# Transformer block on one core: attention input work by pairs of batches instead of all four at once

## The edit

The projections, the rotary step, the splits and the packing run once for batches 0 and 1 (`h = 0`) and once for batches 2 and 3 (`h = 1`), each over 256 tokens. TensorE does the conditional products of batches 0 to 2, the first pair's six projections, the product of batch 3, and then the second pair's projections with the scores of batch 0 and the first of batch 1 between them. One rotary unit covers two projections of a pair. The values are turned by pairs, as an entry of the scores' order. The exponentials have a ring of 11 tiles of their own, at other places of the memory in each half of the work. The projection weights are loaded ahead of the last adapter, and the output weights straight into their place. After the last batches, batch 2's normalising and splitting go from GpSimd to VectorE, and GpSimd splits the second linear's weights after the last batch's values. Filler multiplies go from (2, 3, 4) in front of and between the scores to none, and ahead of the output projection from 10 to 8.

```diff
-PROJ_BANK = (4, 5, 6, 7, 0, 1)
+PROJ_BANK = ((4, 5, 6), (0, 1, 7))
+UNITS = PROJ // 2
 ROT = 1 + GROUPS
-S_BANK = (2, 3, 4)
-ST_BANK = (5, 6, 7)
+S_BANK = (4, 5, 2)
+ST_BANK = (3, 6, 7)
 LATE = D_CHUNKS - 3
 PARTS = ("late 0", "late 1", "early")
-ORDER = [x for b in range(NB) for x in [(part, b, r) for part in PARTS for r in range(2)] + [("max", b, 0)]]
-FIRST = 11
+ORDER = [x for b in range(NB) for x in [(part, b, r) for part in PARTS for r in range(2)] + [("max", b, 0)]
...
+FIRST = 12
 ST_ORDER = [0, 4, 2, 6, 1, 5, 3, 7]
 ON = NB - 1 + GROUPS
+LOW = NB - 2 + GROUPS
...
-RING = 12
-WARM = (12, 2, 2, 3, 4, 10)
+RING = I_TILES
+WARM = (12, 2, 8)
...
-        with nc.sbuf_tensor("more1", [P, 4, T], F32) as more1:
+        with nc.sbuf_tensor("ring1", [P, RING, T], F32) as ring1:
             pass
         projw = sb("projw", [P, 2, KB, PROJ * P], F32R)
+        with nc.sbuf_tensor("raw_wow", [P, 2, KB, H], F32) as raw_wow:
+            pass
         wow = sb("wow", [P, 2, KB, H], F32R)
+        with nc.sbuf_tensor("ring0", [P, RING, T], F32) as ring0:
+            pass
         guA = sb("guA", [P, 2, KB, 4, R], F32R)
-        with nc.sbuf_tensor("more0", [P, 4, T], F32) as more0:
-            pass
         guB = sb("guB", [P, 2, IP], F32R)
...
-        places = [stage_flat[:, 0:2048], stage_flat[:, 2048:4096], raw[:, 4096:6144], raw[:, 6144:8192]]
-        adapter = [places, places[2:] + places[:2]]
+        adapter = [raw[:, 4096:6144], raw[:, 6144:8192], stage_flat[:, 0:2048], stage_flat[:, 2048:4096]]
...
-            if n < 8:
-                return slots[:, n, :]
-            return (more1 if i else more0)[:, n - 8, :]
+            return (ring1 if i else ring0)[:, s % RING, :]
+        def pair_tokens(h):
+            return slice(2 * S * h, 2 * S * h + 2 * S)
+        def proj_out(t, h):
+            return bank[PROJ_BANK[h][t // 2]][:, 2 * S * (t % 2):2 * S * (t % 2) + 2 * S]
+        def input_out(m, h):
+            return bank[2 * h + m][:, :].rearrange("p (o n) -> p o n", o=2)
...
-                    for b in range(1, NB):
-                        load_adapter(0, b)
+                    load_adapter(0, 1)
+                    load_adapter(0, 2)
                     for k in range(KB):
                         sp.dma_start(raw_proj[:, k, :], proj_w[:, PROJ * P * k:PROJ * P * (k + 1)]).then_inc(s_rawp[k], 16)
-                if i == 0:
-                    sp.wait_ge(s_condb, 2)
-                    sp.wait_ge(s_rawp[KB - 1], 16)
-                    sp.dma_start(stage_flat[:, 2048:4096], wo_w).then_inc(s_raw[0], 16)
-                if i == 0:
+                    load_adapter(0, 3)
+                    sp.dma_start(raw_wow[:, 1, :, :].rearrange("p k n -> p (k n)"), wo_w).then_inc(s_raw[0], 16)
...
+                def pack_k(h):
+                    u, at = 2 * i + h, pair_tokens(h)
+                    sp.wait_ge(s_khi, u + 1)
+                    for c in (0, 2):
+                        sp.dma_start(packed(k4[:, :, at], c), f(khi[:, at])).then_inc(s_pack[h], 16)
+                    sp.wait_ge(s_klo, u + 1)
+                    sp.dma_start(packed(k4[:, :, at], 1), slots[:, 2, at]).then_inc(s_pack[h], 16)
+                def pack_q(h, j):
+                    u, at = 2 * i + h, pair_tokens(h)
+                    sp.wait_ge(s_qhi, u * GROUPS + j + 1)
                     for c in (0, 1):
-                        sp.dma_start(packed(q4[:, :, j, :], c), f(sq[:, j, :])).then_inc(s_pack, 16)
-                    sp.wait_ge(s_qlo, i * GROUPS + j + 1)
-                    sp.dma_start(packed(q4[:, :, j, :], 2), slots[:, R_SLOT[1 + j], :]).then_inc(s_pack, 16)
+                        sp.dma_start(packed(q4[:, :, j, at], c), f(sq[:, j, at])).then_inc(s_pack[h], 16)
+                    sp.wait_ge(s_qlo, u * GROUPS + j + 1)
+                    sp.dma_start(packed(q4[:, :, j, at], 2), slots[:, R_SLOT[1 + j], at]).then_inc(s_pack[h], 16)
...
+                pack_k(0)
+                sp.wait_ge(s_q4, 2 * i + 2)
+                for j in range(GROUPS):
+                    pack_q(0, j)
+                pack_k(1)
+                pack_q(1, 0)
                 load_shift(0)
+                for j in range(1, GROUPS):
+                    pack_q(1, j)
                 load_shift(1)
...
+                def input_hi(h):
+                    at = pair_tokens(h)
+                    for m in range(2):
+                        act.wait_ge(s_cond, (2 * i + h) * 2 + m + 1)
+                        nc.scalar.activation(xc[:, 0, 2 * m:2 * m + 2, at], input_out(m, h), ACT.Copy).then_inc(s_xchi, 1)
+                def k_hi(h):
+                    at = pair_tokens(h)
+                    act.wait_ge(s_krope, 2 * i + h + 1)
+                    nc.scalar.activation(khi[:, at], slots[:, 2, at], ACT.Copy).then_inc(s_khi, 1)
+                def k_masked(h, g):
+                    at = pair_tokens(h)
+                    act.wait_ge(s_khi, 2 * i + h + 1)
+                    nc.scalar.activation(sk[:, g, at], f(khi[:, at]), ACT.Copy, scale=keyrow[:, g:g + 1]).then_inc(s_km, 1)
+                def q_hi(h, j):
+                    at = pair_tokens(h)
+                    act.wait_ge(s_rope, (2 * i + h) * GROUPS + j + 1)
+                    nc.scalar.activation(sq[:, j, at], slots[:, R_SLOT[1 + j], at], ACT.Copy).then_inc(s_qhi, 1)
+                def q_pair(h, j):
+                    act.wait_ge(s_qhi, (2 * i + h) * GROUPS + j + 1)
+                    nc.scalar.activation(sp2[:, j // 2, 2 * h:2 * h + 2, :, j % 2, :].rearrange("p b h n -> p (b h) n"),
+                                         f(sq[:, j, pair_tokens(h)]).rearrange("p (b n) -> p b n", b=4),
+                                         ACT.Copy).then_inc(s_qpair, 1)
+                def rope_hi(h):
+                    k_hi(h)
+                    for g in range(4):
+                        k_masked(h, g)
+                    for j in range(GROUPS):
+                        q_hi(h, j)
+                        q_pair(h, j)
+                    act.wait_ge(s_cos, (2 * i + h + 1) * UNITS)
+                    nc.scalar.activation(slots[:, 3, pair_tokens(h)], proj_out(PROJ - 1, h), ACT.Copy).then_inc(s_vT, 1)
+                input_hi(0)
                 if i == 0:
-                    project_hi(0)
-                    project_hi(1)
-                for k in range(KB):
-                    act.wait_ge(s_cond, i * KB + k + 1)
-                    nc.scalar.activation(xc[:, 0, k, :], bank[k][:, :], ACT.Copy).then_inc(s_xchi, 1)
-                    if i == 0 and 1 <= k < 3:
-                        project_hi(k + 1)
+                    for k in range(KB):
+                        project_hi(k)
+                rope_hi(0)
                 if i == 0:
                     resident_hi(0)
                     act.wait_ge(s_const, 16 * 4)
...
                 def evacuate(b):
                     act.wait_ge(s_vals, i * 8 + 2 * b + 2)
                     if b:
                         act.wait_ge(s_on, i * (NB - 1) + b)
...
@@ -520,11 +545,9 @@
                 attention_hi(NB - 2)
                 act.wait_ge(s_w2raw, i * 16 + 16)
                 act.wait_ge(s_ST, (i + 1) * 8 * NB)
-                for k in range(KB):
-                    nc.scalar.activation(w2[:, 0, k, :], raw_w2[:, k, :], ACT.Copy).then_inc(s_w2hi, 1)
                 b = NB - 1
                 for j in range(GROUPS):
+                    nc.scalar.activation(w2[:, 0, j, :], raw_w2[:, j, :], ACT.Copy).then_inc(s_w2hi, 1)
                     act.wait_ge(s_onlast, i * GROUPS + j + 1)
                     nc.scalar.activation(att[:, 0, j, S * b:S * b + S], nrm[:, b % 2, S * j:S * j + S],
                                          ACT.Copy).then_inc(s_ahi, 1)
...
-                    pool.wait_ge(s_condb, i * (NB - 1) + 2)
-                else:
-                    pool.wait_ge(s_cond, KB)
+                pool.wait_ge(s_cond, 4 * i + 2)
                 nc.gpsimd.memset(f(arena[:, 4096:8192]), 0.0).then_inc(s_q4, 1)
...
+                def rope_sum(h, j):
+                    x, v = slots[:, R_SLOT[1 + j], pair_tokens(h)], (2 * i + h) * UNITS + (1 + j) // 2
+                    pool.wait_ge(s_sw, v + 1)
+                    pool.wait_ge(s_cos, v + 1)
+                    at = 2 * S * ((1 + j) % 2)
+                    nc.gpsimd.tensor_tensor(x, x, slots[:, v % 2, at:at + 2 * S], ALU.add).then_inc(s_rope, 1)
+                def q_lo(h, j):
+                    x = slots[:, R_SLOT[1 + j], pair_tokens(h)]
+                    pool.wait_ge(s_qhi, (2 * i + h) * GROUPS + j + 1)
+                    nc.gpsimd.tensor_tensor(x.bitcast(F32R), x, f(sq[:, j, pair_tokens(h)]), ALU.subtract).then_inc(s_qlo, 1)
+                for h in range(2):
+                    at = pair_tokens(h)
+                    pool.wait_ge(s_khi, 2 * i + h + 1)
+                    nc.gpsimd.tensor_tensor(slots[:, 2, at].bitcast(F32R), slots[:, 2, at], f(khi[:, at]),
```

(231 more changed lines are left out.)

137 lines of the change are left out of this document (23 added, 114 removed).

## The program it belongs to

```python
x = x + attn(cond(x, cond_weight, itok_B_3_7), wq, wk, wv, wo)
x = x + ffn(cond2(x, itok_B_0_23, W, b, lora_As, lora_Bs), gate..., up..., down...)

# cond:  w = weight[adapter_ids];  einsum('bsi,boi->bso', x, w)        x is (8, 128, 512)
# attn:  q, k, v = x @ wq.T, x @ wk.T, x @ wv.T       32 query heads, 8 key/value heads of 16
#        q = q * cos + rotate_half(q) * sin;  k likewise
#        scores = q k / 4, causal;  softmax;  times v;  @ wo.T
#        (s is 128: the chunk, initial and recent masks let every causal key through)
# cond2: x @ W.T + b + 2 * (x @ A[slot]) @ B[slot]                      rank 16
# ffn:   three 4-bit linears (512 -> 1376, 1376 -> 512), each with a rank 32 term; silu(g) * u
```

## Baseline

| | before |
|---|---|
| median of 3 runs | 393.96 us (391.42 to 395.15) |
| the profiled execution, time / span | 394.77 us / 393.0 us |
| PE, PEld busy | 357.6 us (91%), 257.4 us (65%) |
| DVE, ACT, POOL busy | 225.0 us (57%), 162.5 us (41%), 152.0 us (39%) |
| chain that ended last | PE 71%, DVE 9%, POOL 7%, issue 4%, ACT 3%, DMA 3% |
| second half: conditional products, projections | from 199.5 us, from 214.0 us |
| second half: first turned scores, output projection | 240.7 us, 284.5 us |
| first half: projections, first turned scores, output projection | 27.2 us, 53.9 us, 96.6 us |
| splitting the output weights in the first half, ScalarE (L423) | 1.92 us |

### One profiled run, no edit

How to read it: one execution, slowest core, us unless ns; L and a number is a source line. 1 busy time by engine, 2 the same in 40 slices (tenths; PEclk the granted TensorE clock), 3 DMA queues, 4 the chain that set the end, 5 groups by cost and what they waited for, 6 DMA issues and landing times.

```text
span 393.0 us, 5072 instructions
## 1 busy us (share of the span) xinstructions
PE 357.6 (91%) x1836; PEld 257.4 (65%) x1836; DVE 225.0 (57%) x345; ACT 162.5 (41%) x283; POOL 152.0 (39%) x154
## 2 busy tenths in 40 slices
PE   5999868888999999998999986888899999999894
PEld 1998533222888888886899853322288888888683
DVE  0057676734555489993422667574414448999433
ACT  1256425555334457662002442545411336676200
POOL 6024956679420022332033382557943001423200
PEclk9699999988999999999999999888899999999999
DMA  7952712500217333444084271233030034333002
GB/s 213 416 215 80 280 44 64 204 1 2 92 53 268 137 131 108 157 138 162 0 267 162 82 272 51 58 108 107 3 107 2 11 150 134 135 115 127 0 0 108
DMA packets 21002, 46.80 MB, mean 119 GB/s; under 512 B 2546, under 2 KB 8562, under 8 KB 19698
## 3 DMA queue, kind: packets, MB, share of 16 engines
q1 hardware_dynamic: 18386, 45.28, 32.5%
q10 hardware_dynamic: 2592, 1.20, 1.1%
HBM read 36.37 MB, written 2.10 MB: 98 GB/s over the span
## 4 chain that ended last, share of the span: by engine, by line
PE 71%; DVE 9%; POOL 7%; issue 4%; ACT 3%; DMA 3%; SPq 1%; DVEq 0%; ACTq 0%
PE bank L1192 10%; PE bank L1193 10%; PE bank L955 6%; PE bank L924 5%; PE bank L926 5%; PE bank L925 5%; PE bank L1056 4%; PE bank L1222 3%; PE bank L1223 3%; PE bank L1043 3%; PE bank L1067 3%; PE bank L1197 3%; POOL slots L614 2%; PE bank L948 2%; DMA stage<-in_cond_w_dram 2%
## 5 line engine op out<-in xcount | busy, mean ns | idle before, releaser
L1192 PE MATMUL bank<-arena,wf 128*128 128x512 f32 x176 | 68.5, 389 | 0.0
L1193 PE MATMUL bank<-arena,wf 128*128 128x512 f32 x176 | 68.5, 389 | 0.0
L682 POOL TENSOR_TENSOR xc<-slots,xc 128x512 fp32r<-128x512 f32 x8 | 11.0, 1374 | 78.7 <-ACT xc L565 78.7
L518 ACT ACTIVATE slots<-bank 128x512 f32<-128x512 f32 x48 | 26.2, 603 | 36.8 <-PE bank L1043 36.7
L758 DVE TENSOR_REDUCE mx<-bank 128x4 f32<-128x512 f32 (+1 forms) x48 | 30.5, 677 | 17.3 <-PE bank L1006 9.7
L777 DVE RECIPROCAL nrm<-bank 128x128 f32<-128x128 f32 x32 | 28.1, 916 | 20.8 <-PE bank L1067 20.8
L548 ACT ACTIVATE wf<-stage 128x512 fp32r<-128x512 int32 x32 | 19.8, 630 | 47.5 <-PE bank L1197 40.3
L657 POOL TENSOR_SCALAR_AFFINE_SELECT slots<-slots 128x512 f32<-128x512 f32 x48 | 29.3, 634 | 25.2 <-ACT slots L518 25.1
L1193 PEld LDWEIGHTS bank<-arena,wf 128*128 128x128 f32 x176 | 33.0, 188 | 6.9
L1192 PEld LDWEIGHTS bank<-arena,wf 128*128 128x128 f32 x176 | 33.0, 188 | 6.8
L881 DVE SCALAR_TENSOR_TENSOR slots<-slots 128x512 f32<-128x512 f32 x22 | 34.6, 1573 | 0.8
(11 more groups left out here) (149 smaller groups left out, 796.0 us busy)
## 6 DMA issues: line engine op xcount, KB each, us to landing
stage<-in_gu_q_dram SPq DMA_DIRECT2D x22, 512.0 KB, 3.8
stage<-in_dn_q_dram SPq DMA_DIRECT2D x10, 512.0 KB, 3.3
raw<-in_cond_w_dram SPq DMA_DIRECT2D x4, 1024.0 KB, 8.7
arena<-arena SPq DMA_DIRECT2D x16, 256.0 KB, 2.5
stage<-in_cond_w_dram SPq DMA_DIRECT2D x3, 1024.0 KB, 8.5
arena<-slots SPq DMA_DIRECT2D x8, 256.0 KB, 2.4
stage<-in_c_w_dram SPq DMA_DIRECT2D x2, 1024.0 KB, 4.9
out_dram<-slots SPq DMA_DIRECT2D x8, 256.0 KB, 5.8
```

The source lines that it names most:

```text
L682: nc.gpsimd.tensor_tensor(hid(n, 1), slots[:, U_SLOT[n % 4], :], f(hid(n, 0)), ALU.subtract).then_inc(s_hlo, 1)
L1192: mm(ps[w][:, :], wt[:, w, k, :], xb[:, 0, k, :], start=(k == 0), stop=False)
L1193: mm(ps[w][:, :], wt[:, w, k, :], xb[:, 1, k, :], start=False, stop=(k == KB - 1))
```

## Expected

TensorE (91% busy) was taken to set the pace, so only its idle or filler time could be won: 393.96 - 4.2 (tail) - 1.2 (front) + 2.0 (first half) = 390.6 us, range 385.5 to 396.

## On the chip

The edit cost 2.1% of the run time.

The changed kernel takes 402.51 us (median of 4 runs, 401.75 to 403.5), the kernel before 394.55 us in the same comparison: a ratio of 1.0209, 95% interval 1.0134 to 1.0285. It is 2.1% slower, where the prediction forecast 390.6 us and gave 385.5 to 396 as its range.

What follows compares the result with a forecast made beforehand.

Steps and rivals of the forecast that it cites:

- the start of the first half: First half: output-weight conversion (1.92 us, ScalarE) precedes the second pair's input copy, projection weights arrive just in time; 2 us lost.
- The tail's term: Before the output projection: conversions moved behind, batch 2 on VectorE, TensorE starts earlier; 2.1 us a half, 4.2 won.
- The front of the second half: Last projections to first turned scores: interleaving leaves a chain about 16 us long, ending near 239.5 us; 1.2 us won.
- The price of narrow multiplies: Projections: 144 multiplies at about 0.12 us instead of 72 at 0.227, about 1 us more per half, hidden in the chain.
- The rival the prediction named: Second pair's rotary steps, packing and shift transfer serialise, 4 us later each half, 398 us; slower by over 1%: 0.18.

## Afterwards

### Why the prediction was wrong

- **The measured outcome.** The change made the kernel 2.1% slower (402.5 us against 394.55), and the main cause is two waits at the start of the first half: VectorE holds the first pair's input and the projection weights behind a wait for small constants, and ScalarE converts the output weights ahead of copying the second pair's input. The second half has neither. The stretch from the first conditional product to the first turned scores grew by 6.7 us in the first half (43.9 to 50.6) and by 0.3 in the second. With both orders mended, and all of the work by pairs kept, the kernel took 395.5 us, 7.0 less (6.1 by the two ratios), ratio to before 1.0055 (1.0019 to 1.0091), and the stretch was 45.1 us.
- **The step that failed: the start of the first half, put at "2 us lost".** The prediction saw the projection weights arrive just in time and the output weights' conversion in the way, and put 2.0 us on both, where 6.7 were lost. First, it looked at transfers of weights and missed the wait for small constants at the head of VectorE's program. VectorE passes it at 22.2 us. Before, TensorE waited for nothing behind it; now the first pair's input is ready to be split from 18.5 us on, four parts of the weights follow in the same order, and TensorE waits 2.3 us for them. With this wait alone moved the stretch was 48.1 us, 2.5 less, and the kernel took 399.6 us. Second, ScalarE's 1.9 us conversion made TensorE idle for 2.8 us, and behind that idleness the granted clock was at its lower level: projections came every 0.21 us instead of 0.12. Moving the conversion behind the input copy as well took another 3.0 us off the stretch, more than its own 1.9.
- **The tail's term, 4.2 us won, was right in its mechanism and cancelled by costs it did not price.** The prediction said that two conversion subtractions on GpSimd hold up the last batch's subtractions, and that with them moved behind, and batch 2's work given to VectorE, the output projection would start as eight filler multiplies end. It did: the gap ahead of the output projection went from 3.9 and 4.0 us to 1.6 and 1.5. But two costs had no term. VectorE's two added operations run beside GpSimd's masks: one mask of a pair took 1.09 us instead of 0.63, a pair 1.67 instead of 1.22, which is 0.9 us in each half. And all four conversion subtractions now run between the last batch's and GpSimd's split of the next linear's input, so that TensorE waits 0.8 us for that split in the first half. In the kernel before with the tail part alone, the stretch from the first values product to the last grew by 2.0 and 0.8 us, and the kernel stood at a ratio of 0.9988 (0.9950 to 1.0026). With the same order but batch 2's work left on GpSimd it took 390.9 us, 0.9916 (0.9884 to 0.9949), 3.3 us won by the ratio and 2.3 by the medians. That the move to VectorE costs the gain is shown by these two kernels; that the masks are all of it is not, as TensorE's clock in that stretch differed too (eight sums in 1.93 us against 1.06), and three kernels with the move had stretches of 32.5 to 33.2 us in the second half at a granted clock of 0.89 to 0.95.
- **Why masks and subtraction got longer.** The Trainium skill, "SBUF — State Buffer", section "Who interferes with whom", says that a VectorE instruction with two SBUF inputs contends with a GpSimd instruction that reads SBUF, over a shared port pair that is an exclusive lock. VectorE's product and subtraction each have two inputs in SBUF, and the masks and GpSimd's subtraction read SBUF. The trace of the tail part alone agrees: the mask that began at 86.96 us, while VectorE's product ran until 87.55, took 0.45 us longer than its 0.63; the one that began at 89.23, while VectorE's subtraction ran until 89.83, took 0.46 longer; and that subtraction, begun at 88.33 beside a GpSimd subtraction that ran until 89.28, took 0.78 longer than the 0.72 of the product. Each was lengthened by what was left of the other, less 0.1 to 0.2 us.
- **The front of the second half, "1.2 us won", was 0.3 lost.** The price of narrow multiplies held (0.12 us each), but the chain behind the fourth conditional product was 18.4 us (231.35 to 249.78), not 16. It goes between VectorE and TensorE at each scores step: TensorE waits 1.5 us for maxima that stand behind the rotary unit and so issues the next projections later. ScalarE's last copy of the pair ends at 249.4, and the shift row, ready at 241.5, is sent only at 246.8 behind the second pair's first query. The trace puts TensorE's last wait down to the shift's transfer; sending it sooner was not tried.
- **The filler's removal had no term.** The change dropped all filler between the projections and the turned scores and left TensorE idle 3.0 us just there. The granted clock of the next 7 us was 0.50 and 0.56, against 0.76 and 0.79 before, and the first values came 1.7 and 1.2 us later behind the first turned scores. With ten filler multiplies back these stages were 5.5 and 6.3 us instead of 7.6 and 6.9. With filler and both orders the kernel took 392.1 us, 0.9990 (0.9951 to 1.0029), against 395.5 us with both orders alone. The filler does not settle the clock by itself: two kernels that kept all of the old filler in that place had 0.50 and a stage of 7.2 us in their second halves, so how much of the 2.9 us is the filler's stays open. And the interleaving itself brought no gain that can be measured: work by pairs with the waits cured, the filler back and the tail part in it is level with the kernel before, and so is the tail part alone.
- **The rival the prediction named** (the second pair's steps serialising, 4 us later in each half, 398 us) named the right side but not the mechanism: that would have cost both halves alike, and in the second half the longer chain left only 0.3 us.
- **The range** of 385.5 to 396 us was missed by 6.5 us. It left no room for a second wait at the start, for a price of the work moved to VectorE, or for the lower clock.

### What to carry to other kernels

When work is pulled forward in time, go through each engine's program from its head and ask which waits it passes on the way; a wait for small constants that had held up nothing lengthened this stretch by 2.5 us once the work behind it was due earlier. When idle time of VectorE is filled beside a busy GpSimd, price GpSimd's operations again, and try the reordering without the move first: here the order alone gave 3.3 us by the ratio and the order with the move nothing. And a wait of TensorE ahead of dense multiplies can be charged twice, once itself and once in the clock behind it: taking 1.8 us off a 2.8 us wait shortened the stretch by 3.0.

### What the runs showed of the hardware

- A float32 multiply of 128 by 128 weights with 256 moving columns is issued every 0.12 us at the full clock and every 0.21 us at the lower level; with 512 columns every 0.227 us at the full clock. Halving the width cost about 6% at the full clock (0.24 for two against 0.227).
- Over 8 us that took in the end of TensorE's idle piece of 2.8 us and the projections behind it, the granted clock was 0.79; with a piece of 1.0 us it was 1.00. In the stretch of turned scores, behind 3.0 us of idleness, the clock of the next 7 us was 0.50 to 0.64 in all six cases; but it was also 0.50 in two of the ten cases with filler, where no idle piece in the 8 us ahead was over 1.0 us.
- GpSimd's mask of 128 by 512 took 0.63 us alone and 1.08 to 1.09 when it began while a VectorE operation with two SBUF inputs was running; VectorE's subtraction took 1.50 to 1.52 us when it began beside a GpSimd subtraction, where the product of the same shape took 0.72.
